# One graph network block on eight cores: scores projected first, first normalization on ScalarE and GpSimd, degrees on VectorE

## The diff under test

- TensorE computes y2 and the scores of graph 0 first, as the loads land, with only the hi products of xw between them; the rest of xw of both graphs comes after. The loads are reordered for that. y2 now has the PSUM banks of the second set.
- GpSimd instead of ScalarE makes the hi parts of Wk and of the second graph's x.
- The score constant is one matmul with ones over products that VectorE has summed; it was eight matmuls and one for `ab`.
- Eight matmuls on zeros stand ahead of the first real product. Before, four on zeros opened the banks.
- A block of `hop_one` now runs over all j in one go, and waits for all four alphas of its graph.
- The degrees are no longer matmuls: VectorE sums (adj != 0) * w with `accum_out`, eight instructions on 128 x 512.
- LN0: the row sum falls out of `residual`; ScalarE squares and sums, GpSimd makes the root and the shift in three small instructions, and ScalarE writes x1. Before, VectorE did the statistics and wrote x1.
- LN1 and LN2: epsilon is folded into the aggregated statistics as a third group, and `add_eps` is gone.
- In the hypergraph layer the two graphs alternate in another order; `nodes_of_m2(0)` runs before `edges_of_hw(1)`.
- The roots and the stores of the last two blocks are made one block at a time.

The diff, cut to its core:

```diff
+            def load_w_row(g):
+                sp.wait_ge(lrelu_steps[g], NB + 1)
+                sp.dma_start(w_row[g][:, :], across(adj[g, 0])).then_inc(w_row_loaded[g], DMA)
 
...
-            load_wb(1)
-            small_loads()
-            sp.dma_start(wvt_raw, wvt.rearrange("(k p) c -> p k c", p=P)).then_inc(wvt_loaded, DMA)
-            sp.dma_start(wa_raw, Wk[2].rearrange("(k p) c -> p k c", p=P)).then_inc(wa_loaded, DMA)
-            load_next_xt()
-            load_adjt(0)
-            load_adjt(1)
+            load_vec()
+            load_wb(0, 0)
+            load_wb(0, 1)
+            load_wvt()
+            load_wa(0)
+            load_wa(1)
+            load_ab()
+            load_next_xt(0)
+            load_next_xt(1)
+            load_adjt(0, 0)
+            load_wb(1, 0)
+            load_wb(1, 1)
+            load_bk()
+            load_adjt(0, 1)
+            load_adjt(1, 0)
             load_x(0)
+            load_adjt(1, 1)
+            load_rows()
+            load_adj(0)
+            load_w_row(0)
             load_x(1)
-            sp.dma_start(b1_row[:, :], across(b1)).then_inc(rows_loaded, DMA)
-            sp.dma_start(b2_row[:, :], across(b2)).then_inc(rows_loaded, DMA)
-            load_adj(0)
-            sp.wait_ge(al_lo_done[0], NB)
-            sp.wait_ge(al_hi_done[0], NB)
-            sp.dma_start(w1_raw, w1t.rearrange("(k p) c -> p k c", p=P)).then_inc(w1_loaded, DMA)
+            load_w_row(1)
             load_adj(1)
-            sp.wait_ge(inc_done[0], NB)
-            sp.dma_start(w2_raw, W2.rearrange("(k p) c -> p k c", p=P)).then_inc(w2_loaded, DMA)
-            sp.dma_start(gamma_raw, across(gamma)).then_inc(w2_loaded, DMA)
-            sp.dma_start(beta_raw, across(beta)).then_inc(w2_loaded, DMA)
+            load_w1()
+            load_w2()
             store(0, 0, 2)
             store(0, 2, 4)
             store(1, 0, 2)
-            store(1, 2, 4)
-            sp.wait_ge(stored, 4 * DMA)
+            store(1, 2, 3)
+            store(1, 3, 4)
+            sp.wait_ge(stored, 5 * DMA)
 
         @block.tensor
         def _(pe):
...
+
+            def zero_fill(n):
+                pe.wait_ge(ident_done, 3)
+                for _ in range(n):
+                    nc.tensor.matmul(bank[1][1], zeros[:, 0:P], zeros[:, :])
...
+            def project_first_hi(r):
+                pe.wait_ge(wb_hi_done, 1)
+                pe.wait_ge(xt_hi_done[0], 2 * r // NB + 1)
+                product(bank[0][r], [(at(xt_hi[0], 0, r), wb_hi[:, 0, :])], stop=False)
+
+            def project_first_lo(r):
+                pe.wait_ge(wb_lo_done, 1)
+                pe.wait_ge(xt_lo_done[0], 2 * r // NB + 1)
+                product(bank[0][r], [(at(xt_hi[0], 0, r), wb_lo[:, 0, :]), (at(xt_lo[0], 0, r), wb_hi[:, 0, :])],
+                        start=False, stop=False)
...
+            def score_constant():
+                pe.wait_ge(vcols_done, 2)
+                pe.wait_ge(constants_done, 2)
+                nc.tensor.matmul(bank_const, f32(bk_ones[:, :]), const_parts[:, :]).then_inc(score_ps, 1)
+
+            def score_weights():
...
-                    nc.tensor.matmul(bank_const, vcols[:, 2 * DB + q % DB:2 * DB + q % DB + 1].to_broadcast([P, P]),
-                                     vcols[:, q:q + 1], start=(q == 0), stop=False)
-                nc.tensor.matmul(bank_const, ones_row[:, :], ab_in[:, :], start=False, stop=True)
                 pe.wait_ge(wvt_loaded, DMA)
                 halves = vcols[:, 0:2 * DB].rearrange("p (s a) -> p a s", a=DB)
...
+            def first_y2(k, r):
+                x_part = 2 if k else 2 * r // NB
+                pe.wait_ge(wa_hi_done, k + 1)
+                pe.wait_ge(wa_lo_done, k + 1)
+                pe.wait_ge(xt_hi_done[0], x_part + 1)
+                pe.wait_ge(xt_lo_done[0], x_part + 1)
+                wait_score_weights()
+                pe.wait_ge(vcols_done, 3)
+                last = product(bank_y2[r][:, 0:DA], three(at(xt_hi[0], k, r), at(xt_lo[0], k, r),
+                                                          wa_hi[:, k, :], wa_lo[:, k, :]),
+                               start=(k == 0), stop=(k == DB - 1))
+                if k == DB - 1:
+                    last.then_inc(y2_ps[0], 1)
+
+            def next_y2(r):
+                if r == 0:
                     pe.wait_ge(xt_lo_done[1], DB)
                     pe.wait_ge(score_cols[0], 2)
-                pe.wait_ge(wa_hi_done, 2)
-                pe.wait_ge(wa_lo_done, 2)
-                for r in blocks:
-                    if g == 1:
-                        pe.wait_ge(y2_lo_done[0], r + 1)
-                        if r == NB - 1:
...
-            def hop_one(g):
-                if g == 0:
-                    pe.wait_ge(y2_lo_done[1], NB)
-                    pe.wait_ge(score_cols[1], 2)
-                    pe.wait_ge(lrelu_steps[1], 1)
+            def hop_one(g, r):
+                if r == 0:
+                    for j in range(NB):
+                        pe.wait_ge(al_hi_done[g], j + 1)
+                        pe.wait_ge(al_lo_done[g], j + 1)
+                pe.wait_ge(xw_done[g], r + 1)
                 for j in range(NB):
-                    pe.wait_ge(al_hi_done[g], j + 1)
-                    pe.wait_ge(al_lo_done[g], j + 1)
-                    for r in range(NB):
-                        if g == 1 and j == 0:
-                            pe.wait_ge(xw_done[1], r + 1)
-                        a_hi, a_lo = at(al_hi[g], j, r), at(al_lo[g], j, r)
-                        product(bank[g][r][:, 0:DA], [(a_hi, y2_hi[g][:, j, :])], start=(j == 0), stop=False)
-                        product(bank[g][r][:, 0:D], [(a_hi, y2_lo[g][:, j, :])], start=False, stop=False)
-                        last = product(bank[g][r][:, 0:DA], [(a_lo, y2_hi[g][:, j, :])],
-                                       start=False, stop=(j == NB - 1))
-                        if j == NB - 1:
-                            last.then_inc(hop1_ps[g], 1)
+                    a_hi, a_lo = at(al_hi[g], j, r), at(al_lo[g], j, r)
...
-            def degrees():
-                pe.wait_ge(v_done[1], V_FIRST + NB - 1)
-                for g in range(G):
-                    pe.wait_ge(inc_t_done[g], NB)
-                    pe.wait_ge(w_steps[g], 2)
-                    for r in range(NB):
-                        last = product(bank_deg[:, r, g, :], [(at(inc_t[g], e, r), w_col[g][:, e, :])
-                                                              for e in range(NB)])
-                last.then_inc(dn_steps, 1)
...
             pe.wait_ge(ident_done, 2)
-            keep_warm(8)
-            zero_banks()
-            project_first(0, 0, 1, 2, 3)
-            project_first(1, 0, 1, 2, 3)
+            keep_warm(4)
+            zero_fill(5)
             vector_columns()
-            add_hop_biases()
-            project_first(2, 0, 1)
-            score_columns()
-            project_first(2, 2, 3)
-            project_y2(0, 0, 1, 2, 3)
-            project_xw(0, 1)
+            zero_fill(3)
+            score_constant()
+            project_first_hi(2)
+            score_weights()
+            project_first_hi(3)
+            project_first_hi(0)
+            first_y2(0, 1)
+            first_y2(0, 2)
+            first_y2(0, 0)
+            first_y2(1, 0)
+            first_y2(1, 1)
+            first_y2(1, 2)
+            first_y2(0, 3)
+            first_y2(1, 3)
+            project_first_hi(1)
+            project_first_lo(1)
+            project_first_lo(3)
+            next_y2(0)
             transpose_si(0)
-            project_y2(1, 0, 1, 2, 3)
-            project_xw(2, 3)
+            project_first_lo(0)
+            next_y2(1)
+            next_y2(2)
+            project_first_lo(2)
+            next_y2(3)
+            project_second(0)
+            project_second(1)
             transpose_si(1)
-            hop_one(0)
-            hop_one(1)
-            hop_two(0, 0, 1)
-            degrees()
-            hop_two(0, 2, 3)
-            hop_two(1, 0, 1, 2, 3)
-            edges_of_x(0)
-            edges_of_x(1)
...
+            def squares_of(g, r):
+                act.wait_ge(mean_terms_done[g], r // 2 + 1)
+                nc.scalar.activation(x1_b2[g][:, r, :], xw[g][:, r, D:2 * D], ACT.Square,
+                                     bias=minus_mean[g][:, r:r + 1], accum_out=squares[g][:, r:r + 1]
+                                     ).then_inc(squares_done[g], 1)
+
+            def x1_out(g, r):
+                act.wait_ge(x1_shift_steps[g], 2 * (r // 2) + 2)
+                nc.scalar.activation(x1[g][:, r, :], xw[g][:, r, D:2 * D], ACT.Identity, bias=x1_shift[g][:, r:r + 1],
+                                     scale=rstd[0][g][:, r:r + 1]).then_inc(x1_done[g], 1)
 
...
+                dve.wait_ge(vcols_done, 1)
+                nc.vector.scalar_tensor_tensor(
+                    const_junk[:, :, :], vcols[:, 0:2 * DB].rearrange("p (s a) -> p s a", a=DB), 1.0,
```

(157 more changed lines are left out.)

778 lines of the change are left out of this document (383 added, 395 removed).

## The program it belongs to

```python
Xw = x @ Wv + bv
sj, si = Xw @ aw[:d, 0], Xw @ aw[d:, 0]
e = leaky_relu(sj[:, None, :] + si[:, :, None] + ab[0], negative_slope=0.2)
alpha = adj * exp(e)
T = alpha / (alpha.sum(-1, keepdims=True) + 1e-12)
H = x @ Wk[0] + bk[0] + (T @ x) @ Wk[1] + bk[1] + (T @ T @ x) @ Wk[2] + bk[2]
x = layernorm(x + relu(H))                       # LN0
Inc = (adj != 0); w = adj[:, 0, :]
Dn = 1 / (Inc @ w); Be = 1 / Inc.sum(axis=1)     # 0 where the sum is 0
conv = lambda v, W, b: Dn * (Inc @ (Be * (Inc.T @ (v @ W.T)))) + b
h = layernorm(relu(conv(x, W1, b1))) * gamma + beta       # LN1
x = layernorm(x + conv(h, W2, b2) + x)                    # LN2
```

## Where the time went without the edit

| what | value |
|---|---|
| time, median of 2 runs | 136.84 us (134.85 to 138.83) |
| the profiled execution: its time | 134.47 us |
| span of its slowest core (5) | 132.9 us |
| spans of the 8 cores | 127.0 to 132.9 us |
| mean granted clock, by core | 0.932 to 0.969 |
| PE busy, core 5 | 119.6 us (90%) |
| DVE busy | 94.3 us (71%) |
| ACT busy | 59.0 us (44%) |
| POOL busy | 21.7 us (16%) |
| PE on the chain that ended last | 66% of the span |

### Profiler output for the unedited kernel

One profiled execution on the slowest core, in us unless ns is written; L12 is line 12 of the kernel. 1 busy time (PEld: TensorE's weight loads), 2 busy tenths in 40 slices (PEclk: granted clock), 3 DMA queues, 4 the chain that ended last, 5 costly groups with the idle time before them and its releaser, 6 DMA issues.

```text
span 132.9 us, 2772 instructions; the slowest of 8 cores (127.0 to 132.9 us)
## 1 busy us (share of the span) xinstructions
PE 119.6 (90%) x789; PEld 109.1 (82%) x789; DVE 94.3 (71%) x263; ACT 59.0 (44%) x123; POOL 21.7 (16%) x31
## 2 busy tenths in 40 slices
PE   4967999999889979999989999999999999999900
PEld 4855989788479889999988987787899999999900
DVE  1406344714999998858999799688798954749962
ACT  2542121359999654000123695262818406550360
POOL 4000000000000000002122000000015968920340
PEclk9998555999999999959999999999999999999985
DMA  2999999000002886650000000000000000000044
GB/s 81 166 267 257 332 296 280 27 0 2 0 0 18 240 289 245 166 159 0 0 0 0 5 2 0 0 0 5 2 0 0 0 7 0 0 5 0 0 153 166
DMA packets 7282, 10.53 MB, mean 79 GB/s; under 512 B 475, under 2 KB 3940, under 8 KB 7268
## 3 DMA queue, kind: packets, MB, share of 16 engines
q1 hardware_dynamic: 6836, 9.84, 25.1%
q10 hardware_dynamic: 432, 0.52, 1.8%
HBM read 9.31 MB, written 1.05 MB: 78 GB/s over the span
## 4 chain that ended last, share of the span: by engine, by line
PE 66%; DVE 12%; issue 7%; DMA 4%; ACT 3%; SPq 2%; POOL 1%; DVEq 1%; POOLq 1%; ACTq 0%
PE banks L267 61%; DMA bk_in<-L_gnn_bk 4%; PE banks L279 3%; DVE attn L864 2%; DVE big_lo L794 1%; SPq L201 1%; DVE two_lo L794 1%; PE banks L323 1%; POOL rstd L1260 1%; DVE stats L949 1%; ACT attn L623 1%; DVE xw L922 1%; DVE inc_t L875 1%; ACT two_hi L563 1%; DVE xw L939 1%
## 5 line engine op out<-in xcount | busy, mean ns | idle before, releaser
L1260 POOL TENSOR_TENSOR rstd<-var,minus_half 128x2 f32<-128x2 f32 x12 | 8.5, 707 | 105.4 <-DVE var L953 105.4
L267 PE MATMUL banks<-two_hi,big_hi 128*128 128x258 f32 x32 | 9.4, 293 | 2.0 <-ACT si_row L563 1.2
L563 ACT ACTIVATE two_hi<-x 128x256 fp32r<-128x256 f32 x8 | 3.3, 420 | 17.0 <-DVE x L959 17.0
L267 PE MATMUL banks<-one_hi,big_hi 128*128 128x256 f32 x32 | 9.8, 306 | 0.0
L267 PE MATMUL banks<-one_lo,big_hi 128*128 128x256 f32 x32 | 9.8, 305 | 0.0
L267 PE MATMUL banks<-one_hi,big_lo 128*128 128x256 f32 x32 | 9.8, 305 | 0.0
L267 PE MATMUL banks<-w_hi,big_hi 128*128 128x256 f32 x32 | 9.4, 295 | 0.0
L267 PE MATMUL banks<-two_hi,big_lo 128*128 128x258 f32 x32 | 9.0, 283 | 0.0
L267 PE MATMUL banks<-w_hi,big_lo 128*128 128x256 f32 x32 | 9.0, 282 | 0.0
L267 PE MATMUL banks<-w_lo,big_hi 128*128 128x256 f32 x32 | 9.0, 282 | 0.0
L563 ACT ACTIVATE one_hi<-xw 128x256 fp32r<-128x256 f32 x16 | 6.0, 411 | 6.8 <-DVE xw L1008 3.5
(11 more groups left out here) (146 smaller groups left out, 391.2 us busy)
## 6 DMA issues: line engine op xcount, KB each, us to landing
adj_in<-adjt SPq DMA_DIRECT2D x4, 512.0 KB, 9.9
adj_in<-adj SPq DMA_DIRECT2D x2, 1024.0 KB, 7.2
x_in<-x SPq DMA_DIRECT2D x2, 512.0 KB, 12.4
out<-xw SPq DMA_DIRECT2D x4, 256.0 KB, 2.2
xw<-L_gnn_Wk SPq DMA_DIRECT2D x4, 128.0 KB, 4.3
attn<-xt SPq DMA_DIRECT2D x2, 256.0 KB, 6.8
attn<-L_gnn_W SPq DMA_DIRECT2D x1, 512.0 KB, 7.8
adj_in<-L_gnn_W SPq DMA_DIRECT2D x1, 512.0 KB, 3.9
```

The lines of the kernel that those rows point to most:

```text
L267: last = nc.tensor.matmul(to, left, right, start=(start and t == 0), stop=(stop and t == len(terms) - 1))
L563: nc.scalar.activation(dst, src, ACT.Copy, scale=scale).then_inc(signal, 1)
L1260: nc.gpsimd.tensor_tensor(rstd[n][g][:, b], var[n][g][:, b], minus_half[:, b], ALU.pow).then_inc(rstd_done[n][g], 1)
```

## Forecast, written ahead of the run

TensorE, busy for 90% of the span, was taken to set the time. Terms of minus 6.5, 3.6, 1.6 and 0.8 us and plus 1.5 us summed to 11 us off 134.5 to 136.8 us: 125 us, range 120 to 131 us.

## Timing with the edit

Change in run time: -6.9%.

The changed kernel takes 127.77 us (median of 11 runs, 124.91 to 130.64), the kernel before 135.7 us (median of 10, 134.51 to 138.95). The ratio of after to before is 0.931, with a 95% interval of 0.923 to 0.939. Some runs of either kernel are longer because cores of one half of the chip show a lower granted clock; this ratio leaves them out, so it is a little lower than the quotient of the medians, and of the changed kernel it keeps three runs, of 124.91, 125.91 and 126.39 us.

The account below looks back on a forecast made before the run.

Parts of the forecast that it names:

- Front: Up to the end of the first hop: y2 first ends that hop near 43.5 us instead of 50 us, minus 6.5 us.
- LN0: Making x1: VectorE stays about as full, longer chain over ScalarE and GpSimd, less matmul work hiding it: plus 1.5 us.
- Degrees: 32 two-column matmuls at 53.0 to 56.7 us leave TensorE: minus 3.6 us, and about minus 1.6 us for the clock.
- Tail: End of the kernel: no epsilon step, smaller last root and store, minus 0.8 us.
- The strongest way to the other side: First hop waits for all alphas, front gains nothing, LN0 stalls several us per graph, clock falls: about 138 us; slower 0.03.

## Review

### Why the prediction was right, and where a step of it failed

The prediction gave 125 us, 120 to 131 us, faster with 0.91; 127.77 us was measured. The total held, but two terms of the sum did not: 11 us were foretold and 7.9 us came (6.0 us on another chip). That 127.77 us lies in the range is owed in part to its width of 11 us, and in part to luck, as the gain foretold for the front did not come and the loss foretold for LN0 did not either.

**Main cause: TensorE no longer makes the degree sums, and VectorE has room for them only because LN0 left it.** With the 32 two-column matmuls put back into the changed kernel it took 130.2 us and not 125.9 us (the median of the three runs of the changed kernel that the ratio keeps); the stretch of the second hops grew from 11.2 to 16.4 us, and the median core's span from 122.4 us (123.1 us in a second profile) to 127.6 us. But the same move made alone in the kernel before gained nothing that the runs show: 134.57 us beside 133.97 us (ratio 0.999, 0.970 to 1.028), with VectorE busy for 23.4 of 24 us. And with LN0 put back on VectorE in the changed kernel it took 131.6 us, TensorE standing idle for 3.0 us ahead of the edge products while VectorE was busy. Without the degree move the rest of the change gains 1.9 us of span (129.5 to 127.6 us; 1.4 us by all runs on that chip), which is no more than front and tail together, so the move of LN0 shows no gain of its own either; it was not tried alone, and neither was another order of VectorE's list. The sizes fit: from the second hops to the end of the edge products the kernel before takes 26.0 us, in which VectorE has 22.1 us of work (medians of 8 cores). Without the degree matmuls TensorE needs 20.7 us for that stretch, less than VectorE's 22.1 us, and only with LN0 gone does VectorE's work fall to 18.6 us, degree sums included.

**Degrees, foretold at minus 5.2 us (3.6 us for the matmuls, 1.6 us for the clock behind them): right.** Measured minus 5.5 us in that stretch; put back into the changed kernel, they cost 4.5 to 5.2 us of span. Thin matmuls added to the changed kernel cost 5.2 us there, wide ones 3.9 us with the granted clock at 1.00; the rest, 1.3 us, is the low clock that follows thin ones (0.63 in the 8.1 us behind them on one core). A mean of 0.63 is the lower of the two levels, 1.2 GHz, for a part of that window. The Trainium skill says in "TensorE: Matmul & The Clock Gate", The HAM clock gate, that the array's default is 1.2 GHz and recent activity releases it to 2.4 GHz. The trace agrees on the default: at the start of both kernels the 512-column matmuls on zeros come 0.43 us apart, and once the clock has risen such matmuls come 0.23 us apart (in the run with more of them in front). The share of busy time does not tell which matmuls count as activity: TensorE was recorded as busy all through both runs, and the clock fell behind the two-column matmuls alone.

**Front, foretold at minus 6.5 us: failed, minus 1.0 us.** The step that failed took the slowest core of the profile as the rule: there the first hop ran from 37.1 to about 50 us because its clock stood at 0.57 in front; on the other seven cores it began at 31.2 to 33.9 us, and the median of its last matmul is 45.2 us. The end foretold, 43.5 us, was nearly met (44.2 us); the start of the comparison was not there. TensorE was also working nearly all of that time (on core 4 for 20.7 of the 22.2 us from 9.0 us to the first hop), so scores that come 8 us earlier free little. The forecast itself said that about 15 us of projections remain, and should have added them up from their start: on core 4 the first real product came at 8.9 us and no longer at 5.5 us, and the eight blocks of three matmuls of the first y2 took 0.77 us each where the old order needed 0.36 us. The late start is a matter of the loads and not of the engine that splits: the first part of Wk had landed at 8.0 us, where the old order had it at 4.6 us, and GpSimd's split then took 0.62 us. The pace was set by seven semaphore waits ahead of each three matmuls, which after the first blocks had nothing left to wait for: with more zero matmuls in front, the pace was the same on the cores that ran at the full rate, and with the repeated waits also removed a block took 0.36 us, the first hop began at 30.4 us and not 33.1 us, and the kernel took 123.8 us. The 1.0 us that was gained is read from the traces, and was not tried alone: the row-wise first hop runs in 11.1 us, without the gaps of the old one (12.7 us, with one of 1.0 us between two matmuls where it stood for an alpha).

**LN0, foretold at plus 1.5 us because VectorE would stay as full and the chain is longer: failed.** The edge products follow the second hops without a wait in both kernels, and take 8.6 and 8.8 us; inside them TensorE waits for x1 for 0.5 us in before and for 0.7 us in after. So the longer chain cost 0.2 us. Over the second hops and the edge products of core 4 VectorE's busy time fell from 22.3 us (of 26) to 18.9 us (of 21), although it gained degree sums; over the whole run it did stay as full as foretold (94.3 and 95.3 us on the slowest cores). The forecast weighed the length of one chain and left out what VectorE had to do in this stretch; with LN0 back on VectorE the span of the median core is 5.0 to 5.7 us longer.

**Tail, foretold at minus 0.8 us: right in kind, minus 1.1 us.** This rests on the two traces; it was not tried alone.

**The strongest way to the other side**, a front that gains nothing and stalls in LN0 with a falling clock, came true in its first half, as the front gained 1.0 us; but TensorE did not stand for the alphas ahead of the first hop. In LN0 the stalls came only with the degree sums and LN0 both on VectorE, 3.0 us with a falling clock behind them.

### What to carry to other kernels

- Before an engine's work is moved, ask whether the receiving engine is full in that very stretch; two moves can each show no gain alone and save 4 to 5 us of 134 together.
- Read several cores before a wait or a start time of the slowest one is taken as the rule; one low clock in front moved it by 4.6 us here, against the median core.
- Ahead of short groups of matmuls, wait for each semaphore value once: seven satisfied ones cost TensorE's queue about 0.4 us a time here.

### What the hardware showed that was not expected

- TensorE ran the first y2 of after at half the rate on all 8 cores (matmuls of 258 columns 0.21 us apart, later 0.12 us), until 14.0 to 17.4 us. On five cores the granted clock shows it: on core 0 TensorE stood for 2.0 us until 8.8 us, and from 9.6 to 16.4 us the clock reads 0.50. On cores 2, 3 and 4 the column reads 1.00 all the time and is wrong: the record of the clock has its first entry, a rise, at 14.2 to 14.8 us, and the matmuls on zeros ahead of the gap were already 0.43 us apart. So there the clock had not yet risen, and a stretch ahead of the first entry reads as 1.00. The spacing of equal matmuls shows the rate in both cases.

```profile
9.60:16.40 6.80, 6.80 (x27) 6.01 (x27) 4.23 (x10) 1.00 (x4) 2.61 (x5) 0.50 0.89 277
```

- With more zero matmuls in the gap, the matmuls were 0.12 us apart within the blocks of the whole first y2 on four of the 8 cores; on one they stayed at half the rate throughout, and on three the clock fell during it. So filling the gap helped, and did not hold the clock everywhere. The Trainium skill says in "Advanced Engine Details and Errata", Clock Domains, that the array's clock is gated to 1.2 GHz when idle and that its sequencer is not behind that gate. The trace agrees: the clock fell behind the gap, and the row of waits set the pace of 0.77 us a block at the full rate as at half of it.
- Seven waits that were all satisfied cost 0.77 - 0.36 = 0.41 us per block, 0.06 us each, where the matmuls run at the full rate. At half the rate a block takes 0.77 us with them and 0.64 us without, so the cost hides in part behind the matmuls, and the views show no idle time.
- The loads of W2, gamma and beta had landed 8.4 us after the issue of the last of them on the slowest core of after, and stood in its chain; TensorE waited 1.6 us there for what hangs on them, and at most 0.5 us on the other seven. In the second profile of the same kernel this wait was 2.9 us on its slowest core. In the changed kernel the load of W2 also waits for the degree sums of graph 0, whose buffer it takes.
